# Whole fp32 operands for the graph layers and the second LSTM, with weight remainders in halves

## What was changed

The graph layers no longer split anything. TensorE transposes raw x, multiplies it with a weight that was centred by one product (so that the mean drops out), VectorE scales by the reciprocal deviation and adds the bias, and adjacency, the second graph weight and the second LSTM's weights are used as whole fp32 in one matmul each where three were. The second adjacency has its columns sorted into even and odd tokens, so that the first LSTM's state lies contiguous for the second LSTM; the high and low parts of it that stream 6 reads are made apart by ScalarE and GpSimd (units hb). Bias products, row sums and clears of PSUM banks are gone. Loads are split between two queues and reordered, the warm-up products are 9 (11 before) with 4 more ahead of the first expert products, and GpSimd makes the remainders of the weights in halves of 256 columns (512 before). The raw weights have a buffer of their own. The order of units changes on every engine. The diff, cut to its core:

```diff
-        "warm y0 rs y1 v0 w0 v1 b0 v2 w1 b1 z0 y3 z1 y2 v3 w3 b3 a0 a1 w2 z3 X10 b2 z2 a3 X00 a2 X30 X20 X40 X41 "
-        "Et0 X50 H41 X51 Ex0 H51 El0 Ew00 Ew01 X60 Eo0 X61 Et1 Eb00 Eb01 H61 Eb02 Ex1 X62 El1 Eb03 H62 Eq00 Eo1 "
-        "Eq01 Eq02 Eb10 Eb11 X63 Et2 Eb12 X64 H64 Ex2 Eq03 X65 El2 H65 Eq10 Eb13 X66 Eo2 H66 Eb20 Eq11 Eq12 Eq13 "
-        "Eb21 Et3 Eq20 Eb22 Eb23 Ex3 Eq21 Eq22 El3 Ew31 Ew30 Eo3 Eq23 Eb30 Eb31 Eb32 Eb33 Eq30 Eq31 Eq32 Eq33",
+        "warm9 t2 wc t0 t1 u2 t3 u1 u0 u3 y1 y0 y2 z0 z1 y3 a1 a0 z2 X10 a2 z3 X00 a3 X20 X30 X40 X50 Et0 X41 H41  "
+        "Ex0 X51 El0 H51 Eo0 fill4 Ew00 Ew01 Eb00 Eb01 X60 Et1 Eb02 X61 H61 Eb03 Ex1 X62 El1 H62 Eq00 Eo1 Eq01 Eq02  "
+        "Eb10 Eb11 X63 Et2 X64 Eq03 H64 Ex2 Eb12 X65 El2 H65 Eb13 Eo2 Eq10 X66 H66 Eb20 Eq11 Eq12 Eb21 Et3 Eq13 Eb22  "
...
-        "table adj lh0 gw lh1 sums y0 lw0 y1 w0 lh3 w1 lw1 z0 lh2 y3 lw2 lw3 z1 y2 w3 lw4 lw5 a1 w2 z3 a0 lw6 G10 "
-        "z2 a3 T10 G00 a2 T00 G30 G20 T30 G40 T20 T40 ew0 ew1 eb G50 T50 G41 Ex0 T41 G51 T51 ew2 G60 T60 Eo0 Em00 "
-        "Em01 G61 Ex1 Em02 T61 Em03 ew3 G62 Eo1 T62 Em10 Em11 G63 T63 Em12 G64 Ex2 T64 G65 T65 Eo2 Em13 G66 Em20 "
-        "T66 Em21 Em22 Em23 Ex3 Eo3 Em30 Em31 Em32 Em33",
+        "load table t2 wc t0 t1 t3 lw0 adj y1 y0 y2 y3 a1 a0 ew0 G10 a2 lw1 T10 G00 lw2 a3 T00 G20 G30 T20 T30 ew1  "
+        "G40 hb0 T40 G50 eb hb1 T50 G41 hb2 Ex0 T41 lw3 hb3 G51 Eo0 T51 ew2 Em00 Em01 G60 T60 ew3 Em02 G61 lw4 Ex1  "
+        "T61 Em03 G62 Eo1 T62 Em10 G63 T63 Em11 G64 Ex2 T64 G65 T65 Em12 Em13 Eo2 G66 T66 Em20 Em21 Ex3 Em22 Em23  "
+        "Eo3 Em30 Em31 Em32 Em33",
...
-        "ls0 ls1 ln0 ls2 ll0 ln1 ls3 ll1 gb sums y0 ln3 y1 w0 ll3 ln2 w1 ll2 z0 y3 z1 y2 w3 a1 eb0 z3 w2 eb1 a0 "
-        "C10 eb2 z2 a3 K10 C00 L10 a2 K00 L00 C30 eb3 C20 K30 eb4 C40 K20 L30 L20 K40 Es0 L40 C50 En0 K50 C41 L50 "
-        "b1 K41 Ex0 C51 Ep0 L41 K51 Eg0 L51 Ec0 Er0 Eh0 C60 K60 Es1 L60 Em00 En1 C61 Ex1 Em01 K61 Ep1 Eg1 L61 Ec1 "
-        "Er1 Eh1 Em02 C62 Em03 K62 L62 Em10 Em11 C63 Es2 K63 L63 En2 Em12 C64 Ex2 K64 L64 Ep2 Ef0 Eg2 Ec2 Er2 C65 "
-        "Eh2 K65 L65 Em13 C66 Em20 K66 L66 Ef1 Es3 Em21 En3 Em22 Ex3 Em23 Ep3 Eg3 Ec3 Er3 Eh3 Ef2 Em30 Em31 Em32 "
-        "Em33 Ef3",
+        "ls0 ls2 ls1 ls3 u1 u0 u2 u3 z1 z0 a1 z2 eb0 a0 C10 z3 eb1 a2 C00 eb2 a3 K00 K10 C20 C30 eb3 K20 K30 eb4 C40  "
+        "Es0 K40 C50 b1 En0 C41 Ex0 K50 K41 Ep0 Eg0 Ec0 Er0 Eh0 C51 L41 K51 L51 Em00 Em01 C60 Es1 K60 L60 En1 C61  "
+        "Ex1 K61 Ep1 L61 Eg1 Ec1 Em02 Er1 Eh1 C62 Em03 K62 L62 Em10 C63 Es2 K63 L63 En2 Em11 C64 Ex2 K64 Ep2 L64 Eg2  "
+        "Ec2 Er2 Eh2 Ef0 C65 K65 L65 Em12 Em13 C66 K66 L66 Em20 Es3 Ef1 Em21 En3 Ex3 Em22 Em23 Ep3 Eg3 Ec3 Er3 Eh3  "
+        "Ef2 Em30 Em31 Em32 Em33 Ef3",
...
-        "const lp0 lp1 adj gbias gw lp3 lp2 lw0 lw1 lw2 lw3 lw4 lw5 mask e11 lw6 e13 e10 e12 e20 p0 ew0 ew1 e30 "
-        "e23 e21 e22 e31 p1 ew2 ew3 e4 p2 p3",
+        "const0 lp0 lp1 lp2 lp3 mask lw0a lw0b gbias const1 ew0a ew0b lw1a lw1b lw2a e10 e11 e20 e12 e21 e13 ew1a  "
+        "lw2b p0 hb0 hb1 e22 hb2 hb3 e23 e30 e31 lw3a ew1b lw3b p1 ew2a ew2b ew3a lw4a e4 ew3b lw4b p2 p3",
...
+            bg_v = gnn_w_d[0:1, 2 * P:4 * P].rearrange("s (r h) -> s r h", r=2)
+            for b in range(2):
+                sp.dma_start(x_nat[:, KT * b:KT * b + KT, :], x_v[:, KT * b:KT * b + KT, :]).then_inc(x_loaded[b], 16)
+            sp.dma_start(adj[:, :], adjT_d).then_inc(adj_loaded, 16)
+            sp.dma_start(gb[:, :, :], bg_v.to_broadcast([P, 2, P])).then_inc(gb_loaded, 16)
+            load_weight(sp, "ih1").then_inc(lw_loaded[0], 16)
             sp.dma_start(lb_raw[:, :, :], lstm_b_d.rearrange("h (a g) -> h a g", a=2)).then_inc(lb_loaded, 16)
-            for p in range(1, MP + 1):
-                j = slice(max(0, 2 * p - 3), 2 * p - 1)
-                sp.dma_start(lw_raw[:, j, :], lw_v[:, j, :]).then_inc(lw_loaded[p - 1], 16)
+            load_weight(sp, "ih2").then_inc(lw_loaded[1], 16)
+            load_weight(sp, "hh2").then_inc(lw_loaded[1], 16)
             sp.dma_start(xT[:, :], xT_d).then_inc(xT_loaded, 16)
             sp.dma_start(ew_raw[:, :], expert_w_d).then_inc(ew_loaded, 16)
             sp.dma_start(eb_raw[:, :], expert_b_d).then_inc(eb_loaded, 16)
+            for p in (3, 4):
+                load_weight(sp, f"ih{p}").then_inc(lw_loaded[p - 1], 16)
+                load_weight(sp, f"hh{p}").then_inc(lw_loaded[p - 1], 16)
...
-            def weight_lo(j):
+            def weight_lo(j, half):
 
                 pool.wait_ge(lw_hi_made, j + 1)
-                nc.gpsimd.tensor_tensor(lw_lo[:, j, :], lw_raw[:, j, :], lw_hi[:, j, :].bitcast(F32),
+                c = slice(half * 2 * P, half * 2 * P + 2 * P)
+                nc.gpsimd.tensor_tensor(lw_lo[:, j, c], lw_raw[:, j, c], lw_hi[:, j, c].bitcast(F32),
                                         ALU.subtract).then_inc(lw_lo_made, 1)
 
-            def expert_lo(n):
+            def expert_lo(n, half):
 
                 pool.wait_ge(ew_hi_made, n + 1)
-                c = slice(n * PIECE, n * PIECE + PIECE)
-                if n == 0:
+                c = slice(n * PIECE + half * 2 * P, n * PIECE + half * 2 * P + 2 * P)
+                if n == 0 and half == 0:
                     nc.gpsimd.tensor_tensor(router[:, 1, :], ew_raw[:, R_AT:R_AT + E], router[:, 0, :].bitcast(F32), ALU.subtract)
                 nc.gpsimd.tensor_tensor(ew_lo[:, c], ew_raw[:, c], ew_hi[:, c].bitcast(F32), ALU.subtract).then_inc(ew_lo_made, 1)
...
+                elif kind == "hb":
+                    b = int(n)
+                    pool.wait_ge(hf_ready[b], 1)
+                    pool.wait_ge(hb_hi_even, b + 1)
+                    nc.gpsimd.tensor_tensor(hb_lo[:, 0:T:2, b], h_of_p1[:, b, 0:P], hb_hi[:, 0:T:2, b].bitcast(F32), ALU.subtract)\
+                        .then_inc(hb_lo_even, 1)
...
+            def centred_weight():
+
+                pe.wait_ge(centre_made, 2)
+                pe.wait_ge(gw_loaded, 16)
+                nc.tensor.matmul(centre_ps[:, 0:P], centre[:, :], gw[:, 0:P], start=True, stop=True).then_inc(wc_ready, 1)
 
             def gnn(kind, b):
                 even, odd = bank[2 * b][:, 0:T], bank[2 * b + 1][:, 0:T]
...
+                tile = [slice(k * P, k * P + P) for k in range(KT)]
+                if kind == "t":
+                    pe.wait_ge(ident_made, 2)
+                    pe.wait_ge(x_loaded[b], 16)
+                    if b == 3:
+                        pe.wait_ge(wc_made, 1)
+                    for k in range(KT):
+                        mm = nc.tensor.transpose(odd[:, tile[k]], x_nat[:, b * KT + k, :], ident[:, :])
+                elif kind == "u":
+                    pe.wait_ge(wc_made, 1)
+                    pe.wait_ge(gnn_act[b], 1)
+                    for k in range(KT):
+                        mm = nc.tensor.matmul(even[:, tile[k]], x_t[:, b, tile[k]], wc[:, :], start=True, stop=True)
+                elif kind == "y":
+                    pe.wait_ge(adj_loaded, 16)
+                    pe.wait_ge(gnn_dve[b], 1)
+                    for k in range(KT):
+                        mm = nc.tensor.matmul(odd, u_s[:, b, tile[k]], adj[:, k * T:k * T + T], start=k == 0, stop=k == KT - 1)
                 elif kind == "z":
...
+                    pe.wait_ge(gnn_act[b], 2)
+                    for k in range(KT):
+                        mm = nc.tensor.matmul(even[:, tile[k]], h1[:, b, tile[k]], gw[:, P:2 * P], start=True, stop=True)
+                else:
+                    pe.wait_ge(adj_sorted, 1)
+                    pe.wait_ge(gnn_dve[b], 2)
+                    for k in range(KT):
+                        mm = nc.tensor.matmul(odd, z_s[:, b, tile[k]], adj_even_odd[:, k * T:k * T + T], start=k == 0, stop=k == KT - 1)
                 mm.then_inc(gnn_ready[b], 1)
...
+                pe.wait_ge(hb_lo_even, GB)
+                for u in (PAIR0, PAIR1):
+                    pe.wait_ge(h_lo_ready[u], 1)
+
+            def first_gates(k):
+
+                w, c = SPLIT_WEIGHTS.index("ih1"), lambda q: slice(q * P, q * P + P)
+                r_hi, r_lo = hin_hi[:, k, :], hin_lo[:, k, :]
+                pe.wait_ge(lw_lo_made, 2 * w + 2)
+                pe.wait_ge(gnn_act[k], 3)
+                nc.tensor.matmul(gate_ps(k, 0, I_), lw_hi[:, w, c(I_)], r_hi, start=True, stop=False)
+                nc.tensor.matmul(gate_ps(k, 0, I_), lw_lo[:, w, c(I_)], r_hi, start=False, stop=False)
+                pe.wait_ge(gnn_dve[k], 3)
+                three(gate_ps(k, 0, G_), lw_hi[:, w, c(G_)], lw_lo[:, w, c(G_)], r_hi, r_lo, True, True).then_inc(gate_ready[k], 1)
+                nc.tensor.matmul(gate_ps(k, 0, I_), lw_hi[:, w, c(I_)], r_lo, start=False, stop=True).then_inc(gate_ready[k], 1)
+                three(gate_ps(k, 0, O_), lw_hi[:, w, c(O_)], lw_lo[:, w, c(O_)], r_hi, r_lo, True, True).then_inc(gate_ready[k], 1)
+
+            def pair_gates_x(k, i):
+
+                s, u = STREAMS[k][i][1], k - PAIR0
```

(222 more changed lines are left out.)

248 lines of the change are left out of this document (51 added, 197 removed), and 1 row of the table ORDER.

## The program it belongs to

```python
x = x + gnn_lstm(layernorm(x), adj, ...)     # x: [32, 256, 128]
x = x + moe(layernorm(x), ...)

def gnn_lstm(x, adj, Wg0, bg0, Wg1, bg1, Wih, Whh, bih, bhh):
    h = relu(einsum('ts,bsh->bth', adj, x @ Wg0 + bg0))
    h = relu(einsum('ts,bsh->bth', adj, h @ Wg1 + bg1))
    for p in (1, 2, 3, 4):                   # an LSTM of p steps over windows of p tokens
        nw = T // p
        last = lstm_last(Wih[p-1], Whh[p-1], bih[p-1], bhh[p-1], h[:, :nw*p].reshape(B*nw, p, H))
        h[:, arange(nw)*p + p - 1] = last
    return h

def moe(x, router_w, router_b, W1, b1, W2, b2):   # 32 experts, hidden width 32
    idx = argmax(x @ router_w.T + router_b)
    hid = relu(x @ W1[idx] + b1[idx])
    return relu(hid @ W2[idx] + b2[idx])
```

## Baseline

| what | value |
|---|---|
| time, median of 3 runs | 105.42 us (104.57 to 105.5) |
| span of the profiled execution, slowest core | 104.1 us |
| spans of the other cores | 98.3 to 101.6 us |
| PE busy | 94.3 us (91%) |
| DVE busy | 73.0 us (70%) |
| ACT busy | 55.1 us (53%) |
| POOL busy | 35.3 us (34%) |
| first product of stream 6 | 52.04 us |

### One profiled run, no edit

The page is one execution under the profiler, slowest core; times in us unless marked ns, Lnnn a source line. Parts: engine busy times, 40 slices in busy tenths (PEclk is TensorE's granted clock), DMA queues, the critical chain, the costliest instruction groups (busy, mean ns, idle before and its releaser), DMA issues.

```text
span 104.1 us, 1876 instructions; the slowest of 8 cores (98.3 to 104.1 us)
## 1 busy us (share of the span) xinstructions
PE 94.3 (91%) x627; PEld 84.6 (81%) x627; DVE 73.0 (70%) x197; ACT 55.1 (53%) x131; POOL 35.3 (34%) x66
## 2 busy tenths in 40 slices
PE   4926989999998699997999999999999999999990
PEld 1316869999896489986879999999999999899980
DVE  0629894314889787397967899898888687765731
ACT  4033746444898591566645755848436482321800
POOL 6575923967034233931720802341200000300000
PEclk9995885556999995899999999999999999999999
DMA  2899999000000000000000000000001000000101
GB/s 72 147 243 309 312 342 312 17 0 0 6 3 3 0 3 0 0 6 0 0 0 0 0 0 0 6 0 0 3 0 57 0 0 18 32 6 0 50 0 50
DMA packets 2425, 5.20 MB, mean 50 GB/s; under 512 B 400, under 2 KB 1264, under 8 KB 2288
## 3 DMA queue, kind: packets, MB, share of 16 engines
q1 hardware_dynamic: 2416, 5.09, 16.6%
HBM read 4.56 MB, written 0.52 MB: 49 GB/s over the span
## 4 chain that ended last, share of the span: by engine, by line
PE 78%; DVE 9%; DMA 5%; ACT 2%; issue 2%; SPq 1%; DVEq 0%
PE bank L505 13%; PE bank L506 12%; PE bank L507 12%; DMA x_nat<-in_x_nat 5%; PE bank L736 4%; PE bank L658 3%; PE bank L663 3%; PE bank L659 3%; PE bank L533 3%; PE bank L530 2%; DVE hb_hi L995 2%; PE bank L536 2%; PE bank L633 2%; PE bank L669 2%; PE bank L648 2%; PE bank L634 2%
## 5 line engine op out<-in xcount | busy, mean ns | idle before, releaser
L834 ACT ACTIVATE gact<-bank,gbias 128x256 f32<-128x256 f32 (+1 forms) x52 | 21.4, 489 | 11.4 <-PE bank L663 5.3
L428 POOL TENSOR_TENSOR x2T<-h_of_p,xT 128x64 f32<-128x64 f32 (+6 forms) x18 | 7.0, 414 | 17.6 <-DVE h_of_p L996 17.6
L505 PE MATMUL bank<-xn2T_hi,ew_hi 128*128 128x256 f32 x32 | 11.8, 368 | 0.0
L505 PE MATMUL bank<-hb_hi,lw_hi 128*128 128x256 f32 (+1 forms) x30 | 10.9, 365 | 0.1
L408 POOL TENSOR_TENSOR lw_lo<-gact,lw_hi 128x512 fp32r<-128x512 f32 x7 | 9.3, 1341 | 4.4 <-ACT lw_hi L778 4.4
L401 POOL TENSOR_TENSOR ve<-mv,eps 128x2 f32<-128x2 f32 x8 | 2.1, 262 | 24.7 <-DVE mv L898 24.7
L507 PE MATMUL bank<-hb_lo,lw_hi 128*128 128x256 f32 (+1 forms) x30 | 10.2, 340 | 0.0
L506 PE MATMUL bank<-hb_hi,lw_lo 128*128 128x256 f32 (+1 forms) x30 | 10.2, 340 | 0.0
L506 PE MATMUL bank<-xn2T_hi,ew_lo 128*128 128x256 f32 x32 | 9.0, 282 | 0.0
L507 PE MATMUL bank<-xn2T_lo,ew_hi 128*128 128x256 f32 x32 | 9.0, 280 | 0.0
L840 ACT ACTIVATE tc<-cell 128x256 f32<-128x256 f32 (+1 forms) x15 | 6.4, 432 | 3.5 <-DVE cell L975 2.2
(11 more groups left out here) (158 smaller groups left out, 302.7 us busy)
## 6 DMA issues: line engine op xcount, KB each, us to landing
gact<-in_lstm_w SPq DMA_DIRECT2D x3, 512.0 KB, 8.7
ew_raw<-in_expert_w SPq DMA_DIRECT2D x1, 1040.0 KB, 12.9
xT<-in_xT SPq DMA_DIRECT2D x1, 512.0 KB, 10.5
out_x<-x_nat SPq DMA_DIRECT2D x4, 128.0 KB, 1.9
x_nat<-in_x_nat SPq DMA_DIRECT2D x2, 128.0 KB, 2.6
adj_raw<-in_adjT SPq DMA_DIRECT2D x1, 256.0 KB, 4.2
x_nat<-in_x_nat SPq DMA_DIRECT2D x1, 256.0 KB, 5.4
gw_raw<-in_gnn_w SPq DMA_DIRECT2D x1, 256.0 KB, 5.9
```

The costliest lines, as they stand in the source:

```text
L428: nc.gpsimd.tensor_tensor(view(x2T[:, at:at + n]), h, view(xT[:, at:at + n]), ALU.add)\
L505: nc.tensor.matmul(o, w_hi, r_hi, start=start, stop=False)
L834: nc.scalar.activation(gact[:, BUFFER[k], q, 0:N], gate_ps(k, i, q), ACT.Tanh if q == G_ else ACT.Sigmoid, bias=gbias[:, b:b + 1]).then_in ...
```

## Timing with the edit

The kernel now needs 10.9% less time.

The kernel after took 93.61 us (median of 4 runs, 93.27 to 94.05) against 105.46 us. The ratio is 0.891, with a 95% interval of 0.884 to 0.898: 11.8 us or 11% faster. The profiled execution took 93.8 us, with a span of 91.7 us on its slowest core, core 3.

A forecast was written before the change was run, and what follows sets the result against it. It took the first half as bound by TensorE's products at a poor clock and the relay of high and low parts; 3.1 - 2 + 3.5 + 3 + 3 = 10.6 us off 105.4 gave 95 us, range 90.5 to 101.

The forecast's parts named there:

- the start: Graph part: it starts on raw x, estimated 3.5 us sooner.
- Clock: First half: denser fp32 work may bring the clock, 0.50 from 18 to 24 us, back earlier; 0 to 6 us, taken as 3.
- Price of a whole product: One whole fp32 product of contiguous columns, replacing three strided split ones (0.70 us), bounded by four contiguous split ones, 0.46 us.
- Second LSTM: Second LSTM: whole products for strided split ones save 2.4 us, dropped clears an estimated 0.7; 3.1 us in the sum.
- relays: Graph part and second LSTM: shorter relays of high and low parts behind TensorE's products save some 3 us.
- Graph part: Graph part: whole products 13 us against 96 split ones at 11, 2 us dearer; start 3.5 us sooner, shorter relays besides.
- The way to slower: Graph part: whole products at half clock, 26 us instead of 20, weights' remainders late; about 107 us; slower overall had chance 0.05.

## Afterwards

### Why the prediction was right, and where its terms were not

The prediction was 95 us in a range of 90.5 to 101, and 93.61 us was measured. Its sum was 10.6 us, the measured gain 11.8 us. The direction and the place were right: 11.2 of the 12.4 us between the slowest cores' spans lie ahead of the third LSTM, which began at 40.81 instead of 52.04 us, and the 51 us behind changed by 1. But two terms were wrong in kind and two causes had no term. That the sum still came near is in part luck: the start gave 0.5 us in place of 3.5, and row sums and bias products (2.5 us) and GpSimd's halves (1.7 us), which were not in the sum, made up for it.

**What made the kernel faster.** Three parts of like size, found by going from before to after in steps. With products on zeros in TensorE's waits the kernel before had full clock on every core and took 101.1 us: the clock is 3.9 us. With the new graph part, loads, order and layout, but the second LSTM split and the remainders in one piece, at all but full clock, it took 98.2 us: 2.9 to 3.6 us, by times or by ratios. What is inside this step was not run apart. The other 4.0 to 4.6 us, to 93.6 us, are the whole products of the second LSTM and GpSimd's halves; the halves undone alone cost 1.7 us, which leaves 2.3 to 2.9 us for the second LSTM, if the two add up. The stage's own length agrees: 18.5 us split at full clock, 16.1 us whole, as medians of the cores.

**Clock (taken as 3 us from 0 to 6; measured 3.9).** Right in direction and near in size. TensorE's granted clock before was 0.916 on the slowest core, with stretches at 0.50: two behind waits of 1 us and more, the longest, from 15 to 25 us, behind one of 0.5 us. After, it was 0.997 or more on every core of the profiled execution. Without its warm-ups and fills the new kernel still held that and took only 94.8 us. The forecast named denser fp32 work as the reason. That is likely and not shown alone: a wait of 1.04 us left one core of the new kernel at 1.00, where the old one fell behind 1.02 us.

**Price of a whole product (bounded at 0.46 us for 256 columns).** Measured 0.445 us, and 0.22 us for 128 columns, against 0.117 us for a split contiguous product: 3.8 times as much. The Trainium skill, page FP8 and Floating Point Precision, section TensorE Precision Notes, gives true FP32 four passes; the trace agrees.

**Second LSTM (3.1 us, from strided operands and clears).** The size is near (2.3 to 2.9), the reason wrong. It was put down to TensorE's strided products at 0.23 us. With the second LSTM of the new kernel put back to three split products, on contiguous columns, 66 at 0.117 us or 7.7 us, against 22 whole ones at about 0.44 us or 9.7 us, TensorE had less to do, and the kernel took 98.7 us, 5.1 us longer. VectorE, which makes each high and low part of the state, was busy 15.0 of the 16 us from 24 to 40 us (13.1 after). TensorE waited for it 5.6 us in that stage in place of 1.9, once for 1.9 us, and the stage became 2.4 us longer at full clock. Most of the rest is the clock, which fell on six of eight cores behind the wait of 1.9 us. Going back to whole operands there costs TensorE time and saves VectorE's, which was the short one. The prediction had this only in its relays, 3 us for both stages.

**Graph part (2 us dearer, 3.5 us sooner, some relay).** The start moved by only 0.5 us: the first product on the input stood at 6.97 us before and at 6.47 us after, since TensorE then waited 1.1 us for a load that took 5.2 us to land. The missed step is that a kernel that needs x raw still needs x. At full clock (the old kernel with its waits filled), on each kernel's slowest core, from the first product to the second LSTM, and less 36 split products of the first LSTM (4.2 us), the old graph part took 17.3 us (7.05 to 28.54 us) and the new one 14.0 us (6.47 to 24.71). The products that the prediction counted came out as it had them, 11 us before and 13 after. What shrank is the rest, from some 6 us to 1. In the old part it was 1.5 us of waits, some 1.8 us of products on zeros in other waits, and 2.5 us of row sums and bias products (twelve, 0.12 to 0.31 us each on average by kind); the new part has no wait and none of these products. The waits are the prediction's relay term. Row sums and bias products were named there as going, but had no term: that was the missed 2.5 us.

**GpSimd's halves (not in the sum).** With the remainders in one piece the new kernel took 95.3 us, 1.7 us more. In one piece a remainder lasts 1.28 us, and a VectorE instruction with two inputs in SBUF that starts inside it ends only behind it: the same subtraction took 1.42 us there and 0.34 us when it started ahead of one. In halves GpSimd holds VectorE for 0.7 us at a time. That this came through because VectorE was the short engine is likely, not shown.

**The way to slower (whole products at half clock throughout, 107 us)** didn't come about. Half speed was seen only in the first products: two of 128 columns take 0.86 us on core 3, 0.43 us each, in place of 0.22, and before the first adjacency product at 11.4 us that is over.

### What to carry to other kernels

Splitting fp32 into three cheap products is a trade of TensorE's time against that of the engines that make the parts. Where VectorE or the relay ends last, one whole product of four times the price can be the faster one; compare the stage's busy columns, not only the price of a product. Try products on zeros in TensorE's waits of 1 us before other tuning (here 3.9 us for 19 instructions in the old kernel), and cut GpSimd instructions into pieces where VectorE runs beside them with all its inputs in SBUF. And give every product that goes a term, also the small ones: here twelve of them were 2.5 us.

### What was not expected of the hardware

VectorE instructions with all their inputs in SBUF were held until GpSimd's running remainder ended (0.34 to 1.42 us), though both work on different tiles; those with an input in PSUM (bank in the rows) kept their 0.42 us.

Split products with a strided operand stood 0.23 us apart at granted clock 1.00 and at 0.50 alike, so a drop of the clock among them cost next to nothing; contiguous ones went from 0.117 us to 0.21 us, with the second LSTM split on contiguous columns (core 1, 32 to 34 us).

The granted clock of a record isn't all of TensorE's speed. In the kernel after, core 3 shows 1.00 in every window, yet its early products are half as far apart again as core 0's: four transposes (one record each) take 0.85 us there and 0.57 us on core 0. From the first transpose to the first adjacency product core 3 takes 4.9 us and core 0 takes 3.3, without a wait on either, so that product begins at 11.40 us instead of 9.71 us. At the end core 3 is 1.2 us behind (91.7 and 90.5 us). Over all eight cores the first adjacency product begins between 9.30 and 11.40 us, and the spans, from 89.7 to 91.7 us, follow it almost in the same order; on the other cores loads and waits for VectorE (1.04 us on core 7) have a part in that. Timelines of core 3, then core 0:

```profile
7.35 1.06 PE L550 MATMUL bank<-ident,x_nat 128*128 128x128 f32 x4
8.20 1.06 PE L555 MATMUL bank<-wc,x_t 128*128 128x128 f32 x4
```

```profile
6.86 0.60 PE L550 MATMUL bank<-ident,x_nat 128*128 128x128 f32 x4
7.43 0.71 PE L555 MATMUL bank<-wc,x_t 128*128 128x128 f32 x4
```

The kernel before has it too: its core 0 shows 1.00 from 10 to 12 us with the seven products in each us that core 6 has at 0.50. What sets it, and why the record doesn't show it, was not tried.
